# A two-layer graph network on one core: unit 3's far mask made by the adding DMA, and a new order of VectorE's work around the start of a pass

### What is the reference?

```python
# x: (4096, 128) f32; adj: (4096, 4096) int32, about one entry in 2048 is 1
h = relu(layernorm(x))
x = x + softmax(where(adj > 0, s_src[:, None] + s_dst[None, :], -1e9), axis=1) @ H   # H = h @ W_fc + b_fc
h = relu(layernorm(x))
hh = (h @ W).reshape(4096, 4, 32)                    # layer 1: four heads of 32 columns
e = si[:, :, None] + sj.T[None, :, :]                # per head
e = where(e > 0, e, 0.2 * e)                         # leaky relu: one slope on each side of zero
attn = softmax(where(adj[:, None, :] > 0, e, -9e15), axis=-1)
out = einsum('nhm,mhd->nhd', attn, hh).reshape(4096, 128)
x = x + (gamma * (out - mean) * rsqrt(var + 1e-5) + beta)
```

### What does the change do?

Unit 3 leaves the list of units whose far mask is made by the XOR, so that 13 of 16 units of a pass take the adding DMA. VectorE's order in a pass is written anew for every pass but the first: the comparisons of units 1 and 3 stand ahead of the XORs of units 14 and 15 of the pass before, and the near mask of unit 1 stands behind them. The finishing steps and the parts of the values are spread over pairs 2 to 5 of the pass, and quarter 3's values are read one pair later by ScalarE. No arithmetic changes besides the way in which unit 3's far mask is made.

```diff
--- before.py
+++ after.py
@@ -297,7 +297,7 @@
         DVE_UNITS = (1, 3, 5, 7, 9, 10, 11, 12, 13, 15)
         DVE_CMPS = len(DVE_UNITS)
         EARLY = 4
-        FLIPPED = (1, 3, 14, 15)
+        FLIPPED = (1, 14, 15)
         FIN_STEPS = 5
         OG = 4
         NOG = NB // OG
@@ -348,11 +348,10 @@
         EARLY_MIDDLES = [2]
         for h in range(1, HEADS):
             at = (2 * h - 1) * PAIRS
-            V1_HIGHS.update({at + 5: (h, 0), at + 7: (h, 1), at + 10: (h, 2), at + 11: (h, 3)})
-            V1_RESTS.update({at + 5: (h, 0), at + 7: (h, 1), at + 10: (h, 2), at + 11: (h, 3)})
-            V1_MIDDLES.update({at + 6: (h, 0), at + 9: (h, 1), at + 11: (h, 2), at + 12: (h, 3)})
-            V1_LOWS.update({at + 6: (h, 0), at + 9: (h, 1), at + 11: (h, 2), at + 12: (h, 3)})
-            V1_PRODUCTS[at + 10] = (h, 3)
+            V1_HIGHS.update({at + 5: (h, 0), at + 7: (h, 1), at + 10: (h, 2), at + 12: (h, 3)})
+            V1_RESTS.update({at + 5: (h, 0), at + 7: (h, 1)})
+            V1_MIDDLES.update({at + 6: (h, 0), at + 9: (h, 1), at + 11: (h, 2), at + 13: (h, 3)})
+            V1_LOWS[at + 6] = (h, 0)
 
         added = [u for u in range(HEADS * 2 * NU) if u % NU not in FLIPPED]
         flipped = [u for u in range(HEADS * 2 * NU) if u % NU in FLIPPED]
@@ -1204,54 +1203,77 @@
                         compare_second(h, g, jj, k)
                     keep_near(h, g, jj, k)
 
-                if at * 2 >= EARLY:
-                    take(0)
-                if before and jj == 0:
+                def near(k):
+                    keep_near(h, g, jj, k)
+
+                if not before:
+                    if at * 2 >= EARLY:
+                        take(0)
+                    if at == 0:
+                        first_quarter()
+                        second_half()
+                        row_exponents()
+                        v1_product(nc.vector, dve, 0, 1)
+                    if at == 2:
+                        v1_low(dve, *V1_LOWS[at])
+                    if at == 1:
+                        near(1)
+                    elif at * 2 >= EARLY:
+                        take(1)
+                elif jj == 0:
+                    near(0)
+                    compare_second(h, g, 0, 1)
+                    compare_second(h, g, 1, 1)
                     flip_far(*before, NU - 2)
                     flip_far(*before, NU - 1)
-                if before and jj == 1:
+                    near(1)
+                elif jj == 1:
+                    near(0)
                     sums(*before)
+                    near(1)
                     if g == 0:
-                        v1_low(dve, *V1_LOWS[at])
-                if before and jj == 3:
+                        v1_low(dve, h, 1)
+                elif jj == 2:
+                    take(0)
+                    take(1)
+                    flip_far(h, g, 1)
+                    if g == 0:
+                        v1_first_rest(dve, h, 2)
+                    flip_far(h, g, 3)
+                elif jj == 3:
+                    take(0)
+                    fin_factors(*before)
+                    take(1)
+                    if g == 0:
+                        v1_low(dve, h, 2)
+                        v1_product(nc.vector, dve, h, 3)
+                elif jj == 4:
+                    take(0)
                     fin_both(*before)
-                if before and jj == 4:
+                    take(1)
+                    fin_den(*before)
+                    if g == 0:
+                        v1_first_rest(dve, h, 3)
+                elif jj == 5:
+                    take(0)
+                    fin_reciprocal(*before)
                     fin_add_lone(*before)
-                if at == 0:
-                    first_quarter()
-                    second_half()
-                    row_exponents()
-                if at == 2:
+                    take(1)
+                    if g == 0:
+                        v1_low(dve, h, 3)
+                    fin_rows(*before)
+                else:
+                    take(0)
+                    take(1)
+                if not before and jj == 2:
+                    flip_far(h, g, 1)
+                    flip_far(h, g, 3)
+                if at in V1_LOWS and at > 2:
                     v1_low(dve, *V1_LOWS[at])
-                if at == 0:
-                    v1_product(nc.vector, dve, 0, 1)
-                if at == 1:
-                    keep_near(0, 0, 1, 1)
-                elif at * 2 >= EARLY:
-                    take(1)
-                if jj == PAIRS - 1:
-                    flip_far(h, g, NU - 4)
-                    flip_far(h, g, NU - 3)
-                elif jj == 2:
-                    for n in range(4):
-                        flip_far(h, g, n)
-                elif jj > 3:
-                    flip_far(h, g, 2 * jj - 4)
-                    flip_far(h, g, 2 * jj - 3)
-                if at in V1_LOWS and at > 2 and jj > 1:
-                    v1_low(dve, *V1_LOWS[at])
-                if before and jj == 2:
-                    fin_factors(*before)
                 if at in V1_RESTS:
                     v1_first_rest(dve, *V1_RESTS[at])
-                if before and jj == 3:
-                    fin_den(*before)
-                if at in V1_PRODUCTS:
+                if not before and at in V1_PRODUCTS:
                     v1_product(nc.vector, dve, *V1_PRODUCTS[at])
-                if before and jj == 3:
-                    fin_reciprocal(*before)
-                if before and jj == 4:
-                    fin_rows(*before)
 
             def statistics(g):
                 for n in range(GB):
```

### What did one profiled run look like?

One profiled execution on the slowest core, in us unless ns is written; L12 is line 12 of the kernel. 1 busy time (PEld: TensorE's weight loads), 2 busy tenths in 40 slices (PEclk: granted clock), 3 DMA queues, 4 the chain that ended last, 5 costly groups with the idle time before them and its releaser, 6 DMA issues.

```text
span 688.0 us, 22436 instructions
## 1 busy us (share of the span) xinstructions
PE 614.9 (89%) x9998; PEld 532.0 (77%) x9998; DVE 557.8 (81%) x950; ACT 499.3 (73%) x444; POOL 169.4 (25%) x218
## 2 busy tenths in 40 slices
PE   0889999999999985899999899998999998999970
PEld 0775666666666654899998898998998997998870
DVE  5885766646646667998998989989989989989988
ACT  0774654554654576999799797897997997997732
POOL 1000122222213222233232233223223322312330
PEclk9999999999999996999999999999999999999995
DMA  6874799998998502884895795876777866868862
GB/s 232 344 268 175 286 419 345 353 360 316 347 360 323 213 16 79 154 170 121 168 179 125 138 185 125 167 145 160 141 141 171 163 157 124 166 149 156 154 169 78
DMA packets 31711, 138.31 MB, mean 201 GB/s; under 512 B 3840, under 2 KB 8832, under 8 KB 22144
## 3 DMA queue, kind: packets, MB, share of 16 engines
q0 software_dynamic: 15360, 54.53, 40.4%
q1 hardware_dynamic: 15248, 81.93, 31.4%
q10 hardware_dynamic: 1008, 0.43, 0.2%
HBM read 82.28 MB, written 4.26 MB: 126 GB/s over the span
## 4 chain that ended last, share of the span: by engine, by line
PE 61%; DVE 28%; ACT 5%; issue 3%; DMA 2%; SPq 0%; DVEq 0%; ACTq 0%
PE ps L1489 31%; PE ps L1411 23%; DVE arena_a L931 6%; DVE arena_b L1128 4%; DVE arena_a L922 4%; PE ps L1369 4%; ACT arena_a L694 3%; DVE arena_a L1116 2%; PE ps L1353 2%; DMA arena_b<-in_x_dram 2%; DVE arena_b L1116 1%; DVE arena_b L1143 1%; DVE arena_b L931 1%; DVE cent_hT L1258 1%; PE ps L1347 1%
## 5 line engine op out<-in xcount | busy, mean ns | idle before, releaser
L1489 PE MATMUL ps<-arena_b,arena_a 128*128 128x99 bf16 x6144 | 293.2, 208 | 16.8 <-DVE arena_a L931 12.8
L1489 PEld LDWEIGHTS ps<-arena_b,arena_a 128*128 128x128 fp8e4 x6144 | 280.3, 98 | 23.6 <-DVE arena_a L931 15.2
L694 ACT ACTIVATE arena_a<-arena_a,nsj 128x2048 int8<-128x2048 f32 x128 | 245.6, 1991 | 19.2 <-PE ps L1489 19.2
L1411 PE MATMUL ps<-arena_b,adjT 128*128 128x388 bf16 x1024 | 174.4, 327 | 1.5 <-DVE arena_b L895 1.5
L1411 PEld LDWEIGHTS ps<-arena_b,adjT 128*128 128x128 fp8e4 x1024 | 99.0, 97 | 67.8 <-issue 1.8
L592 ACT ACTIVATE adjT<-ps 128x1024 uint16<-128x1024 uint16 x64 | 62.4, 1020 | 93.0 <-PE ps L1369 92.9
L931 DVE TENSOR_TENSOR arena_a<-arena_a,adjT 128x1024 uint32<-128x1024 uint32 x96 | 116.3, 1224 | 11.3 <-ACT arena_a L694 4.8
L539 POOL DMA_DIRECT2D arena_a<-adjT x80 | 77.3, 966 | 149.4 <-PE ps L1489 149.4
L1489 PE MATMUL ps<-arena_b 128*128 128x99 bf16 x2048 | 100.4, 207 | 5.1 <-DVE arena_b L931 4.5
L1489 PEld LDWEIGHTS ps<-arena_b 128*128 128x128 fp8e4 x2048 | 93.9, 97 | 6.3 <-DVE arena_b L931 6.3
L694 ACT ACTIVATE arena_b<-arena_a,nsj 128x2048 int8<-128x2048 f32 x48 | 92.5, 1991 | 0.8 <-PE ps L1489 0.8
(11 more groups left out here) (161 smaller groups left out, 474.5 us busy)
## 6 DMA issues: line engine op xcount, KB each, us to landing
arena_a<-in_adj_dram SPq DMA_DIRECT2D x64, 1024.0 KB, 7.2
arena_a<-adjT POOLq DMA_DIRECT2D x80, 512.0 KB, 6.1
arena_a<-si_rows SPq DMA_DIRECT2D x8, 1024.0 KB, 4.3
arena_b<-adjT POOLq DMA_DIRECT2D x16, 512.0 KB, 4.8
arena_b<-in_x_dram SPq DMA_DIRECT2D x4, 512.0 KB, 7.4
arena_b<-in_x_dram POOLq DMA_DIRECT2D x16, 128.0 KB, 6.0
x_rows<-arena_b POOLq DMA_DIRECT2D x16, 128.0 KB, 2.7
arena_a<-x_rows SPq DMA_DIRECT2D x2, 1024.0 KB, 5.6
```

The source lines that it names most:

```text
L694: return nc.scalar.activation(unit_i8[slot(u)][:, :, p], srow[g], ACT.Sign, scale=-1.0, bias=nsj[:, h, 2 * n + p:2 * n + p + 1])
L1411: last = nc.tensor.matmul(ps_l0[s % 2][B % 2], adj_f8[:, J // 2, B * P:(B + 1) * P, J % 2], v0[:, J, :], start=(J == 0), stop=(J == NB - 1))
L1489: return nc.tensor.matmul(ps_acc[:, n // 2, at:at + W1], unit_f8[slot(u)][:, n * P:(n + 1) * P, p], v1[:, group].rearrange("q s c -> q (s ...
```

### How long did it take before?

| | before |
|---|---|
| time, median of 3 | 689.91 us |
| profiled execution, its time / its span | 689.83 us / 688.0 us |
| TensorE matmul busy | 614.9 us (89%) |
| VectorE busy | 557.8 us (81%) |
| ScalarE busy | 499.3 us (73%) |
| adding DMAs, queue 0, share of 16 engines | 40.4% |
| chain that ended last, by engine | PE 61%, DVE 28%, ACT 5% |

### Faster or slower?

The kernel now needs 1.5% less time.

The changed kernel takes 678.52 us (four runs, 678.48 to 679.72) against 689.58 us of the kernel before beside it, a ratio of 0.9845 with a 95% interval of 0.9828 to 0.9863. That is 11.1 us less, inside the forecast range and short of the forecast 673.5 us.

What follows compares the result with a forecast made beforehand. TensorE was taken as the limit in layer 1's passes, held up by VectorE where a pass begins. Recoverable losses of 21.7 us, less 5 us kept as remaining, gave a gain of about 16.5 us: 673.5 us, range 668.5 to 682.

Steps and rivals of the forecast that it cites:

- TensorE is the limit, with VectorE in its way where a pass begins: Layer 1's eight passes: 46.0 us of matmuls each, TensorE losing 2.3 and 4.2 us in turn.
- One XOR of 1.18 us taken out of the chain: VectorE's chain at a pass's start: unit 3's XOR goes, part of about 3.5 to 5 us off the chain.
- Two finishing steps and a product moved behind unit 6: VectorE at a pass's start: these leave the chain before unit 6's near mask, part of the 3.5 to 5 us.
- Reads the sums a little earlier: VectorE at a pass's start: earlier reading of the sums, part of the 3.5 to 5 us, not sized alone.
- 0.5 to 1 us a pass, 5 us in all, kept for what remains: Loss left in layer 1's passes: VectorE nearly full in first halves, unit 0's far mask tight; 5 us off the gain.
- 21.7 as recoverable: TensorE's losses at pass starts: three pairs at 6.5 us, 19.5 us, plus about 2.2 us in the last pass.
- VectorE nearly full: First halves after the change: VectorE has little idle time, one reason for keeping 0.5 to 1 us a pass.
- the 4.5 to 5.7 us that the prediction took from the kernel before: Far unit 0: its mask's DMA needs this long to land, with only four near units, 5.8 us, between.
- The rival that the thirteenth transfer delays units 3 to 5 and makes the kernel slower: Landings behind far turns, 3.5 us more in seven passes than given back, 694 us; slower by over 0.2%: chance 0.04.
- The queue has room: The adding DMA queue with a thirteenth transfer a pass: load goes from 67.5% to 73%.

### Why was the prediction right in its direction and range, and too large in its gain?

The forecast was 673.5 us, in 668.5 to 682; the kernel went from 689.58 to 678.52 us, 11.1 us where 16.5 us were forecast.

**The main cause.** VectorE compares units 1 and 3 of the new pass in the time in which it used to wait for TensorE's last near units of the old one. With these two comparisons moved and nothing else, the kernel took 679.38 us, 10.5 us less than the 689.83 us of the kernel before beside it, and its seven passes after the first lost 7.7 us from near unit 0 to far unit 0 where they had lost 17.3 us. Moving only the finishing steps and parts of the values behind near unit 6 gave 686.32 us, and the whole new order, without the new transfer, 678.03 us.

**The forecast that TensorE is the limit, with VectorE in its way where a pass begins: right.** Passes took 48.3 and 50.2 us where 1024 matmuls of 44.9 ns take 46.0 us, and now take 46.9 to 47.9 us, the last 49.2 us. The sum of seven passes fell from 345.7 to 334.2 us, which is the gain.

**One XOR of 1.18 us taken out of the chain: right in the old order, without effect on the time in the new.** With unit 3 moved to the adding DMA and the order left as it was, the kernel took 686.16 us, 3.7 us less. With the order alone it took 678.03 us, and with both 678.52 us. The prediction added the XOR's time to the order's as one sum of 3.5 to 5 us, but both shorten the same wait before near unit 6, and the order ends it by itself: near mask 6 is ready at 520.74 us with the XOR still there, and TensorE comes to it at 522.65 us. Elsewhere in the pass the XOR still costs and the transfer does too. With the XOR kept, three passes wait 0.51 to 0.65 us for a later mask, and without it they do not. The gaps in near unit 7 lose 3.8 us over seven passes with the transfer and 1.3 us without it.

**Two finishing steps and a product moved behind unit 6: a misreading of one step.** One step, of 1.25 us, and the product stood ahead of unit 6's near mask. The other step stood behind it already (0.70 us, from 581.55 us, after the mask at 580.41 us). The wait before near unit 6 went all the same.

**"Reads the sums a little earlier": right, and smaller than it could be.** The comparison of unit 3 takes the buffer of far unit 11 and waits 1.54 us for it. The XOR of unit 14 stands behind it and moves out of the idle time in which it ran before. Measured from the start of far units 14 and 15 on TensorE, the sums started after 2.16 us in the kernel before (516.75 and 514.59 us) and after 1.66 us in the changed one (509.08 and 507.42 us). With the XOR of unit 14 ahead of that comparison they started after 0.75 us.

**0.5 to 1 us a pass, 5 us in all, kept for what remains: this term was too small, by half.** Seven passes lose 12.2 us. From the 23.7 us of before, the prediction counted 21.7 as recoverable, since it left 2 us to the last pass, and took off 5 us. What remained of the 21.7 us was 10.2 us: six passes at 1.5 us each, and 1.2 us more in the last pass than the 2.0 us left to it. By stretches, the seven passes lose 7.7 us from near unit 0 to far unit 0, 3.8 us from near unit 6 to the end of near unit 7, and 1.7 us at one wait of the last pass, less some 1 us by which the other matmuls run faster than 44.9 ns each. The terms, by the trace:

- Near units 0 to 5 take 9.20 us for 8.62 us of matmuls, as VectorE reads the eight banks at 0.48 us each while TensorE writes one in 0.36 us. With the XOR of unit 14 ahead of the comparison of unit 3 they took 8.72 us.
- In the three passes that follow a second half, near unit 5 waits 0.59 us for its mask. These are the first halves, in which the prediction had VectorE nearly full.
- The first transfer of a pass needs 5.8 to 6.4 us from issue to landing from the third pass on, not the 4.5 to 5.7 us that the prediction took from the kernel before. Those were the shortest and the median of six transfers, of which the longest took 7.2 us; the first of a pass took 4.7 and 5.2 us in turn. The four near units that hide it last 5.75 us. TensorE waits 0.32, 0.73 and 0.91 us at far unit 0 in three passes. The prediction had named this place and priced it too low. The wait comes with the tighter boundary and not with the thirteenth transfer: with the two comparisons moved and twelve transfers it is there too, 0.28 to 0.66 us in four passes. With unit 0's far mask by the XOR this wait was gone and the kernel took 676.43 us.
- In near unit 7, six of the seven passes have a gap of 0.19 to 0.75 us without a releaser. The prediction did not have it. By the trace TensorE waits there for its own instructions (last section).
- In the last pass the statistics of the first half still stop TensorE for 1.65 us, as they did before for 1.69 us. The prediction had left this out of what it counted as recoverable.

The rival that the thirteenth transfer delays units 3 to 5 and makes the kernel slower did not come true. "The queue has room" was right as an average and no more: the adding queue took 75.2% of the 16 engines' time over 463 to 607 us, near the 73% forecast, but 101.8% over 520 to 536 us, around near units 6 to 9 of a pass, where the gaps are. The same stretch of the kernel before, 529 to 545 us, had 84.9%. With the XOR kept VectorE did 8.9 us more, and the time was the same.

The Trainium skill, in "DMA: Bandwidth & Descriptors", section "Anatomy of one DMA — SWDGE (gpsimd) path", gives a fit of about 2.0 us plus the bytes at 436 GB/s for a transfer issued by GpSimd; for 512 KB that is an estimate of 3.2 us. The trace does not agree: the adding transfer that comes first in a pass takes about twice that, 5.8 to 6.4 us, and the measurement decides.

### What carries over to other kernels?

Where an engine idles for another at a stage boundary, first look for work of the next stage whose inputs and buffers are already free, and put it into that idle time; here two comparisons of 1.3 us did nearly the whole of it. Do not add the worth of two changes that shorten the same wait, and test each alone. Where two kernels take the same time, look whether they lose it in the same places. When a boundary is tightened, a transfer whose latency was hidden by the old stall comes onto the path, so compare its landing time with the work that will be left to hide it, without the stall. And read a queue's load over the stretch that matters, not over several passes.

### What did the runs show of the hardware?

Near unit 7 of a pass has a gap in mid-unit for which the profile names no releaser ("issue"). It came in no pass of the kernel before nor of the one in which only the finishing steps were moved, and in three to seven passes of each of the other six kernels. The rows of TensorE's timeline just ahead of it and behind it, in the third, fifth and seventh pass of the kernel after:

```profile
384.49 1.27 PE L1511 MATMUL ps<-arena_b 128*128 128x99 bf16 x25
386.26 0.47 PE L1511 MATMUL ps<-arena_b 128*128 128x99 bf16 x7 [0.51 <-issue]
...
479.55 1.09 PE L1511 MATMUL ps<-arena_b 128*128 128x99 bf16 x21
481.21 0.65 PE L1511 MATMUL ps<-arena_b 128*128 128x99 bf16 x11 [0.57 <-issue]
...
574.70 0.92 PE L1511 MATMUL ps<-arena_b 128*128 128x99 bf16 x17
576.37 0.82 PE L1511 MATMUL ps<-arena_b 128*128 128x99 bf16 x15 [0.75 <-issue]
```

From one to the next the split moves back by four matmuls in two passes (25, 21, 17), as something would that comes after a fixed number of TensorE's instructions. In the kernel with the XOR of unit 14 ahead of the comparison, two passes have a second gap, and it comes 128 matmuls after the first, here 9 and 119:

```profile
432.86 0.56 PE L1511 MATMUL ps<-arena_b 128*128 128x99 bf16 x9 [0.19 <-issue]
433.25 5.47 PE L1511 MATMUL ps<-arena_b,arena_a 128*128 128x99 bf16 x119
439.33 0.56 PE L1511 MATMUL ps<-arena_b,arena_a 128*128 128x99 bf16 x9 [0.60 <-issue]
```

A matmul has a weight load beside it, so this is 256 instructions. The Trainium skill, in "Runtime: NRT & Kernel Launch", section "Instruction fetch mechanics", says that an engine's instructions are fetched by DMA in blocks of 16 KiB, 256 instructions, which fits a fixed count. The trace agrees: the page of the kernel after has a queue for them, whose 79 packets have 16,384 bytes each.

```profile
q8 instruction: 79, 1.29, 0.7%
```

The times of these packets settle what the gap is. In the seven passes after the first of all eight kernels, TensorE stopped at 39 such steps, which lie 128 matmuls apart from near unit 7 on, and each time it went on 1.25 to 1.50 us after the latest packet of this queue had ended. At the 23 steps in near unit 7 where it did not stop, the latest packet had ended 1.76 us before or earlier. So the gap is a wait for instructions. The packet itself is not slow; it starts late. In the sixth pass of the kernel after, TensorE passes the step before at 522.06 us, and the packet starts at 525.98 us, ends at 526.93 us, and TensorE goes on at 528.33 us. In the same pass of the kernel before it starts 1.1 us after that step and not 3.9 us.

In the kernel after, the gap falls into a stretch in which the adding queue is full: over 520 to 536 us its DMAs take 101.8% of the 16 engines' time, against 84.9% in the same stretch of the kernel before. That the packet starts late because it queues behind the adding DMAs fits this and was not tried, and stays open.
